# Ten contiguous pieces a layer for the weights of a six-layer transformer kernel on eight Trainium2 cores

## The chip, the cores and the metric

The kernel runs on all eight NeuronCores of one Trainium2 chip. Each core computes one of the eight sequences of the batch and no core talks to another. The metric is the device time of the slowest core in microseconds (us). Each core's span, from its first to its last instruction, is known as well.

## The reference

Input `x` is 8 x 256 x 128 (sequences, tokens, features). First comes an ordinary attention block (16 heads of 64) with residual and layer norm, then six layers, and last a second residual and layer norm. The change lies in the six layers, which are, in f32:

```
for i in range(6):
    x = attn_layer(shift_tokens(x), Wqkv[i], q_scale[i], k_scale[i], Wo[i]) + x
    x = ffn_layer(shift_tokens(x), ln_g[i], ln_b[i], W1[i], b1[i], W2[i], b2[i]) + x
```

`attn_layer` projects to q, k and v with a 128 x 3072 matrix, normalises and rotates q and k, lets each window of 32 tokens look at itself and at the window before it, and projects the 1024 features back to 128. `ffn_layer` is a layer norm, a 128 x 682 matrix, a gate, and a 341 x 128 matrix. So a layer needs 1536 KB of `Wqkv` and 1045 KB of all else.

## The kernel before, in words

The 256 tokens of a core are two tiles of 128, t = 0 and t = 1. Tile 1 runs behind tile 0 by a fixed lag, and the two overlap all through, across layers too. What each engine does, and in which order, is written as numbers: a layer has 8000 beats, tile 1 is `LAG` = 2524 beats late, and each step of each tile has its beat (`PROJECT_QK`, `SCORE`, `PV`, ...). `over_beats` (L156) counts through all beats once for each engine and emits a step where its beat comes up. Beats set only the order of an engine's instructions; when each runs is decided by semaphores.

TensorE (PE) has 2766 matmuls, in a layer and tile: `project_qk` (L565, psA and psB) and `project_v` (L574, psC), then transposes through `ident` (L580), `score` (L604), `weigh` (L623: weights times V), `project_out` (L640), `up` (L649) and `down` (L655).

V has a layout of its own for `weigh`. ScalarE stores V in `V[t]` (in `arena`), and DMAs issued on SyncE's queue (SP, in the profile SPq) copy it within the on-chip memory into `Vw[t]`, where each group of 32 tokens lies beside the group before it. `lay_out_v(l, 0)` (L369) is six DMAs of 128 KB; `cross_v(l)` (L358) brings the last 32 tokens of tile 0 to tile 1 in two DMAs of 64 KB; `lay_out_v(l, 1)` (L369, L371) is six of 128 KB and two of 64 KB. `weigh` waits for all of its tile's DMAs by `v_in[t]`, and `lay_out_v` waits for `v_stored[t]`, which ScalarE raises.

The weights of a layer stand in one half of a double buffer: `wqkv[:, l % 2]`, 12288 bytes in each of 128 partitions, and `rest[:, l % 2]`, 8360 bytes in each (Wo, W1, W2). Before the layers start, SP loads those of layers 0 and 1. Later it issues, in one queue with V's transfers and in the order of the beats: `lay_out_v(l, 0)` at beat 3528; `load_rest(l + 1)` (L344) at beat 3112 of tile 1, which waits for `w2_done`, the last use of that half; `load_wqkv(l + 2)` (L341) at beat 3824 of tile 1, which waits until layer l's last projections are done (`proj_done`, `projv_done`); `cross_v(l)` at beat 4576 of tile 1; and `lay_out_v(l, 1)` at beat 5880 of tile 1, which is beat 404 of tile 0's next layer. SP runs its queue in order, so a wait holds up all behind it, and it does not wait for the landing of what it has issued. `rest` is loaded in this way for layers 2 to 5, in layers 1 to 4, and `wqkv` for layers 2 to 5, in layers 0 to 3.

The first `project_qk` of a layer waits for `wqkv_in`, and `project_out` for `rest_in`.

Of the kernel before, what the change touches and what calls it, by code (L numbers as in the profile page):

```python
# [24 lines left out]
INNER = HEADS * HEAD  # L25
PAIRS = HEADS // 2
HALF = INNER // 2
HALF_HEADS = HEADS // 2
HALF_PAIRS = PAIRS // 2
LAYERS = 6  # L30
# [25 lines left out]
WO, W1 = 0, PAIRS * DIM  # L56
W2 = W1 + 2 * FF
REST = W2 + len(FF_CHUNKS) * DIM

# [47 lines left out]
DEV_STEPS = (6456, 6616, 6632), (6576, 6640, 6808)  # L109
LAST_DEV_STEPS = (3672, 4360, 6808), (3408, 4664, 7576)  # L110
LAY_OUT_V = 3528, 5880
CROSS_V, NEXT_REST, NEXT_WQKV = 4576, 3112, 3824

def constants():

# [34 lines left out]
def need(eng, sem, value):  # L150

    if value > 0:
        eng.wait_ge(sem, value)


def over_beats(layer_beat, last_beats):  # L156

    for beat in range(LAYERS * BEATS + LAG + BEATS):
        for t in range(TILES):
            n = beat - LAG * t  # L160
            if 0 <= n < LAYERS * BEATS:
                layer_beat(n // BEATS, t, n % BEATS)
            elif LAYERS * BEATS <= n < LAYERS * BEATS + BEATS:
                last_beats(t, n % BEATS)


def postln_kernel(nc, d, out):
    ctx = ExitStack()
    with ctx:
        def sb(name, shape, dt=F32):  # L170
            return ctx.enter_context(nc.sbuf_tensor(name, shape, dt))
# [4 lines left out]
        def sems(name):  # L176
            return [sem(f"{name}{t}") for t in range(TILES)]
# [20 lines left out]
        wqkv = sb("wqkv", [PARTS, 2, 3 * INNER])  # L198
        rest = sb("rest", [PARTS, 2, REST])

# [63 lines left out]
        wqkv_in, rest_in = sems("wqkv_in"), sems("rest_in")  # L264
# [20 lines left out]
        gates_done, factors_done, gelu_done, hid_done, w2_done, y_out = (sems(n) for n in ("gates_done", "factors_done", "gelu_done", "hid_done", "w2_done", "y_out"))  # L285
# [32 lines left out]
        @block.sync  # L318
        def _(sp):
            sp.dma_start(xT, d["x"]).then_inc(x_in, 16)  # L320

            def load_qkw(part):
                pairs = slice(QKW_PARTS[part], QKW_PARTS[part + 1])
                sp.dma_start(qkw[:, pairs], d["qkw"][:, pairs]).then_inc(qkw_in[part], 16)

            def load_values(h):
                at = slice(HALF * h, HALF * h + HALF)
                sp.dma_start(vw[:, at], d["vw"][:, at]).then_inc(vw_in[h], 16)

            load_qkw(0)  # L330
            load_qkw(1)
            load_values(0)
            load_qkw(2)
            load_qkw(3)
            sp.dma_start(lw, d["lw"]).then_inc(lw_in, 16)
            load_values(1)
            for dst, name in ((centre, "centre"), (ident, "ident"), (band, "band"), (rotary, "rotary")):
                sp.dma_start(dst[:], d[name]).then_inc(consts_in, 16)

            def load_wqkv(l):  # L340
                sp.dma_start(wqkv[:, l % 2, :], d["wqkv"][l]).then_inc(wqkv_in[l % 2], 16)  # L341

            def load_rest(l):
                sp.dma_start(rest[:, l % 2, :], d["rest"][l]).then_inc(rest_in[l % 2], 16)  # L344

            for l in range(2):
                load_wqkv(l)
                load_rest(l)
                if l == 0:
                    sp.dma_start(scales[:].rearrange("p l n -> p (l n)"), d["scales"].partition_broadcast(PARTS)).then_inc(scales_in, 16)  # L350

            def cross_v(l):

                sp.wait_ge(cleared, 1)
                need(sp, pv_done[1], 2 * l)
                sp.wait_ge(v_stored[0], 2 * l + 2)
                for a in range(2):
                    sp.dma_start(Vw[1][HEAD * a:HEAD * a + WINDOW, 0, a], V[0][PARTS - WINDOW:PARTS, a]).then_inc(v_in[1], 16)  # L358

            def lay_out_v(l, t):  # L360

                sp.wait_ge(cleared, 1)
                if t == 0:
                    need(sp, pv_done[0], 2 * l)
                sp.wait_ge(v_stored[t], 2 * l + 2)
                for a in range(2):
                    at = HEAD * a
                    for i in range(1, BLOCKS):
                        sp.dma_start(Vw[t][at:at + LOOK, i - 1 + t, a], V[t][WINDOW * (i - 1):WINDOW * (i + 1), a]).then_inc(v_in[t], 16)  # L369
                    if t == 1:  # L370
                        sp.dma_start(Vw[1][at + WINDOW:at + LOOK, 0, a], V[1][0:WINDOW, a]).then_inc(v_in[1], 16)  # L371

            def beat(l, t, s):
                if s == LAY_OUT_V[t]:
                    lay_out_v(l, t)
                if t == 1 and s == CROSS_V:
                    cross_v(l)
                if t == 1 and s == NEXT_REST and 1 <= l < LAYERS - 1:
                    for k in range(TILES):
                        sp.wait_ge(w2_done[k], l)  # L380
                    load_rest(l + 1)
                if t == 1 and s == NEXT_WQKV and l < LAYERS - 2:
                    for k in range(TILES):
                        sp.wait_ge(proj_done[k], 4 * l + 4)
                        sp.wait_ge(projv_done[k], 2 * l + 2)
                    load_wqkv(l + 2)

            over_beats(beat, lambda t, s: None)

            for t in range(TILES):  # L390
                sp.wait_ge(y_out[t], 1)
                sp.dma_start(out[tokens(t), :], yo[t][:, :]).then_inc(y_stored[t], 16)
            for t in range(TILES):
                sp.wait_ge(y_stored[t], 16)
# [42 lines left out]
        def _(pe):  # L437
# [118 lines left out]
            def project_qk(l, t, j):  # L556

                if j == 0:
                    for k in range(t + 1):
                        pe.wait_ge(xs_ready[k], l + 1)  # L560
                    pe.wait_ge(wqkv_in[l % 2], 16 * (l // 2 + 1))
                elif j >= 2:
                    pe.wait_ge(sin_done[t], 4 * l + j - 1)
                at = j % 2 * INNER + j // 2 * HALF
                nc.tensor.matmul(psAB[t][j % 2][:, :], XS[:, l, tokens(t)], wqkv[:, l % 2, at:at + HALF], start=True, stop=True).then_inc(proj_done[t], 1)  # L565
# [67 lines left out]
            def project_out(l, t, h):  # L633
                _, _, stored, n = turn_at(l, t, f"C{h}")
                if h == 0:
                    pe.wait_ge(rest_in[l % 2], 16 * (l // 2 + 1))
                    pe.wait_ge(turn_c_stored[t], len(TURNED_IN_C) * (l + 1))
                pe.wait_ge(stored, n + 1)
                for c in range(HALF_PAIRS * h, HALF_PAIRS * h + HALF_PAIRS):
                    mm = nc.tensor.matmul(psC[t][:, 0:128], rest[:, l % 2, WO + DIM * c:WO + DIM * c + DIM], cT[t][:, c, :], start=c == 0, stop=c == PAIRS - 1)  # L640
                if h == 1:
                    mm.then_inc(wo_done[t], 1)
# [495 lines left out]
def layouts(i):  # L1138

    w = {k: np.asarray(v) for k, v in i.items()}  # L1140

    def by_pair(a):
        return a.transpose(2, 0, 1).reshape(DIM, PAIRS, PARTS)

    qk = np.stack([by_pair(w["L0_attn_q_w"]), by_pair(w["L0_attn_k_w"])], 2)
    chunks = [(k * FF + off, m) for k in range(2) for off, m in FF_CHUNKS]
    b1 = np.concatenate([padded(w["L0_ffn_b1"][:, at:at + m].T) for at, m in chunks], 1)
    params = np.concatenate([
        w["L0_attn_q_b"].reshape(PAIRS, PARTS).T, w["L0_attn_k_b"].reshape(PAIRS, PARTS).T, w["L0_attn_l_b"].T,
        w["L0_ffn_ln_g"].T, w["L0_ffn_ln_b"].T, w["L0_ffn_b2"].T, b1], 1)  # L1150
    h = HEAD // 2
    scales = np.stack([x for s in (w["L0_ffn_q_scale"], w["L0_ffn_k_scale"]) for x in (s, np.concatenate([s[:, h:], s[:, :h]], 1))], 1)
    rest = []
    for l in range(LAYERS):
        wo = w["L0_ffn_Wo"][l].reshape(PAIRS, PARTS, DIM).transpose(1, 0, 2).reshape(PARTS, PAIRS * DIM)
        w2 = np.concatenate([padded(w["L0_ffn_W2"][l, off:off + m]) for off, m in FF_CHUNKS], 1)
        rest.append(np.concatenate([wo, w["L0_ffn_W1"][l], w2], 1))
    shared = {
        "qkw": qk, "vw": w["L0_attn_v_w"].transpose(2, 0, 1).reshape(DIM, INNER),
        "lw": w["L0_attn_l_w"].reshape(DIM, PAIRS, PARTS).transpose(2, 1, 0),  # L1160
        "vb": w["L0_attn_v_b"].reshape(INNER), "params": params, "scales": scales.reshape(-1),
        "wqkv": w["L0_ffn_Wqkv"], "rest": np.stack(rest),
    }
    return {k: np.ascontiguousarray(v) for k, v in {**shared, **constants()}.items()}

# [14 lines left out]
```

## Time and profile before

| | us |
|---|---|
| median of 3 runs | 312.41 |
| the three runs | 311.53, 312.41, 313.92 |
| the profiled execution, its own time | 314.3 |
| its span, slowest core (core 6) | 312.5 |
| spans of cores 0 to 7 | 307.9, 307.0, 307.8, 307.9, 310.4, 309.2, 312.5, 309.5 |

The time of the profiled execution is 1.8 us over its longest span. The profile is of core 6, but the other cores' traces are there too, and several rows below are of cores 4 and 7. In a row, `<-` after a number names what ended an engine's idle time; "issue" is time in which the engine waited for nothing that the profile shows. The DMA views list packets by queue: q1 carries what SP issues, and q8, of kind "instruction", carries 16 KB packets, 22 on a core (0.36 MB).

### The profile page before, as it was taken

To read this page: it belongs to the slowest core of one execution; us is meant where nothing else is said; L and a number is where in the kernel's file an instruction comes from. 1 tells how busy PE (TensorE), PEld (TensorE's weight loads), DVE (VectorE), ACT (ScalarE), POOL (GpSimd) and SP (SyncE) were. 2 spreads that over 40 slices of the span, in tenths; PEclk is the share of its full clock that TensorE was granted. 3 is DMA by queue.
4 is the path that set the end of the run, shared out by engine and by line. 5 is a ranking of instruction groups with operands and counts; after the bars stand their busy time and mean duration, and the time that the engine had idled before them with its cause. 6 is when DMAs were issued, how large, how long until landed. Compare 5 with 4: busy or idle time off the path is not lost.

```text
span 312.5 us, 7341 instructions; the slowest of 8 cores (307.0 to 312.5 us)
## 1 busy us (share of the span) xinstructions
PE 279.5 (89%) x2766; PEld 192.4 (62%) x2766; DVE 225.9 (72%) x539; ACT 216.0 (69%) x527; POOL 132.9 (43%) x137
## 2 busy tenths in 40 slices
PE   8999997995899998999978999989999899998842
PEld 5565572565675577755667556866568665586632
DVE  2268637993579996699947889767897679996424
ACT  2489824792469885698946799676997669875362
POOL 9300093973005782067730368602687016780000
PEclk9999999997899999999999999999999999999965
DMA  6999000366000847006490035920254001340000
GB/s 125 374 276 322 35 0 2 101 188 150 3 2 1 236 152 191 2 2 192 133 253 6 0 95 158 286 43 0 67 191 120 2 2 40 79 110 14 2 0 17
DMA packets 10981, 30.99 MB, mean 99 GB/s; under 512 B 2113, under 2 KB 3137, under 8 KB 9410
## 3 DMA queue, kind: packets, MB, share of 16 engines
q1 hardware_dynamic: 10800, 30.48, 33.9%
q8 instruction: 22, 0.36, 0.5%
q14 instruction: 13, 0.11, 0.1%
q10 hardware_dynamic: 146, 0.04, 0.1%
HBM read 19.37 MB, written 0.13 MB: 62 GB/s over the span
## 4 chain that ended last, share of the span: by engine, by line
PE 70%; DVE 7%; ACT 6%; issue 6%; DMA 5%; SPq 5%; POOL 1%; ACTq 0%; DVEq 0%; POOLq 0%
PE psT L580 10%; PE psA L565 7%; PE psC L640 7%; PE psC L574 5%; PE psB L565 5%; DMA Vw<-arena 4%; PE psC L655 4%; PE psA L649 3%; PE psB L623 3%; PE psA L604 3%; PE psB L649 3%; PE psC L482 3%; PE psC L580 2%; SPq L369 2%; PE psA L623 2%
## 5 line engine op out<-in xcount | busy, mean ns | idle before, releaser
L412 POOL TENSOR_TENSOR arena<-arena 128x512 f32<-128x512 f32 x48 | 61.1, 1273 | 91.3 <-DVE arena L1015 90.7
L423 POOL TENSOR_TENSOR arena<-arena,rn 128x512 f32<-128x512 f32 x48 | 49.8, 1043 | 21.4 <-DVE rn L1032 20.0
L580 PE MATMUL psT<-ident,arena 128*128 128x128 f32 x288 | 44.0, 280 | 6.4 <-issue 4.8
L580 PEld LDWEIGHTS psT<-ident,arena 128*128 128x128 f32 x288 | 33.7, 143 | 20.1 <-issue 14.0
L809 ACT COPY kT<-psT 64x512 f32<-64x512 f32 x48 | 27.9, 580 | 11.0 <-PE psT L580 10.9
L702 ACT ACT_TABLE_LOAD x25 | 32.1, 1283 | 2.2 <-issue 1.7
L1021 DVE TENSOR_REDUCE n<-arena 128x8 f32<-128x512 f32 x48 | 31.4, 675 | 0.3 <-ACT arena L792 0.3
L565 PE MATMUL psA<-wqkv,XS 128*128 128x512 f32 x48 | 25.6, 616 | 4.7 <-issue 3.2
L792 ACT ACTIVATE arena<-psA 128x512 f32<-128x512 f32 x24 | 14.2, 592 | 17.9 <-PE psA L565 17.4
L640 PE MATMUL psC<-arena,rest 128*128 128x128 f32 x192 | 26.1, 293 | 0.0
L565 PE MATMUL psB<-wqkv,XS 128*128 128x512 f32 x48 | 25.2, 606 | 0.4 <-DVE arena L1015 0.4
L640 PEld LDWEIGHTS psC<-arena,rest 128*128 128x128 f32 x192 | 24.8, 203 | 0.2
L574 PE MATMUL psC<-wqkv,XS 128*128 128x512 f32 x48 | 24.6, 593 | 0.0
L815 ACT ACTIVATE arena<-arena 128x512 f32<-128x512 f32 x24 | 15.2, 633 | 11.5 <-DVE arena L1043 11.4
L1013 DVE TENSOR_TENSOR arena<-psA,tables 128x512 f32<-128x512 f32 x24 | 16.5, 687 | 8.1 <-ACT arena L792 8.1
L801 ACT COPY arena<-psT 128x512 f32<-128x512 f32 x24 | 14.1, 589 | 8.1 <-PE psT L580 8.1
L408 POOL TENSOR_TENSOR tables<-rotary,scales 128x512 f32<-128x512 f32 x6 | 7.4, 1268 | 28.7 <-DVE Vs L903 28.7
L1067 DVE TENSOR_TENSOR XR<-psC,XS 64x128 f32<-64x128 f32 x24 | 6.9, 289 | 16.4 <-PE psC L640 16.2
L821 ACT COPY arena<-psT 128x512 f32<-128x512 f32 x24 | 14.1, 589 | 6.4 <-PE psT L580 6.3
L1049 DVE TENSOR_REDUCE sums<-arena 128x8 f32<-128x512 f32 x24 | 16.4, 683 | 2.5 <-ACT arena L815 2.3
L792 ACT ACTIVATE arena<-psB 128x512 f32<-128x512 f32 x24 | 14.3, 597 | 4.2 <-PE psB L565 3.5
L1013 DVE TENSOR_TENSOR arena<-psB,tables 128x512 f32<-128x512 f32 x24 | 16.5, 686 | 0.3
(121 smaller groups left out, 604.1 us busy)
## 6 DMA issues: line engine op xcount, KB each, us to landing
wqkv<-wqkv_dram SPq DMA_DIRECT2D x6, 1536.0 KB, 9.1
Vw<-arena SPq DMA_DIRECT2D x72, 128.0 KB, 2.5
rest<-rest_dram SPq DMA_DIRECT2D x6, 1045.0 KB, 6.0
Vw<-arena SPq DMA_DIRECT2D x24, 64.0 KB, 6.3
scales<-scales_dram SPq DMA_DIRECT2D x1, 768.0 KB, 18.3
arena<-vw_dram SPq DMA_DIRECT2D x2, 256.0 KB, 7.7
arena<-qkw_dram SPq DMA_DIRECT2D x1, 512.0 KB, 8.2
arena<-lw_dram SPq DMA_DIRECT2D x1, 512.0 KB, 9.1
```

What stands on the lines that cost most here:

```text
L412: nc.gpsimd.tensor_tensor(qs[t][j], qs[t][j], qc[t][j % 2], ALU.add).then_inc(added[t], 1)
L423: nc.gpsimd.tensor_tensor(heads(qs[t][j]), heads(qs[t][j]), rn[t][:, HALF_HEADS * j:HALF_HEADS * j + HALF_HEADS].unsqueeze(2) .to_broadcas ...
L565: nc.tensor.matmul(psAB[t][j % 2][:, :], XS[:, l, tokens(t)], wqkv[:, l % 2, at:at + HALF], start=True, stop=True).then_inc(proj_done[t], 1)
L574: nc.tensor.matmul(psC[t][:, :], XS[:, l, tokens(t)], wqkv[:, l % 2, at:at + HALF], start=True, stop=True).then_inc(projv_done[t], 1)
L580: mm = nc.tensor.transpose(bank[:, 128 * c:128 * c + 128], source[:, 128 * c:128 * c + 128], ident[:, :])
L640: mm = nc.tensor.matmul(psC[t][:, 0:128], rest[:, l % 2, WO + DIM * c:WO + DIM * c + DIM], cT[t][:, c, :], start=c == 0, stop=c == PAIRS - 1)
L649: mm = nc.tensor.matmul(psAB[t][1 - k][0:m, 128 * c:128 * c + 128], rest[:, l % 2, at:at + m], xg[t][:, :], start=True, stop=True)
L702: nc.scalar.preload_act_table_set(name)
L792: nc.scalar.activation(squares[t][j % 2], psAB[t][j % 2][:, :], ACT.Square).then_inc(squared[t], 1)
L809: last = nc.scalar.copy(kT[t][rows, chunks, a, front[t]:front[t] + PARTS], source[rows])
L1013: nc.vector.tensor_tensor(heads(qc[t][j % 2]), heads(bank[:, :]), cos.unsqueeze(1).to_broadcast([PARTS, HALF_HEADS, HEAD]), ALU.mult).then ...
L1021: nc.vector.tensor_reduce(n2[t][:, HALF_HEADS * j:HALF_HEADS * j + HALF_HEADS], heads(squares[t][j % 2]), AX.X, ALU.add).then_inc(summed[t ...
```

## The change

The two loads of a layer become ten. `wqkv` goes in six pieces of 512 columns (2048 bytes a partition), `rest` in four of 512, 512, 682 and 384 columns. Each piece is a DRAM tensor of its own, so that a piece of one layer is one contiguous stretch (256 KB for `wqkv`'s). The amounts are the same. SP issues `rest`'s four pieces at beats 1500 to 2850 of tile 0 of the layer that uses them (not of the layer ahead), and `wqkv`'s six at beats 1900 to 3900 of tile 1. The two waits of PE ask for 16 per piece.

```diff
+WQKV_CUTS = range(0, 3 * INNER + 1, HALF)
+REST_CUTS = (0, W1 // 2, W1, W2, REST)
+WQKV_PARTS, REST_PARTS = len(WQKV_CUTS) - 1, len(REST_CUTS) - 1
...
-CROSS_V, NEXT_REST, NEXT_WQKV = 4576, 3112, 3824
+CROSS_V = 4576
+LOAD_REST = (1500, 1950, 2400, 2850)
+LOAD_WQKV = (1900, 2300, 2700, 3100, 3500, 3900)
...
-            def load_wqkv(l):
-                sp.dma_start(wqkv[:, l % 2, :], d["wqkv"][l]).then_inc(wqkv_in[l % 2], 16)
-
-            def load_rest(l):
-                sp.dma_start(rest[:, l % 2, :], d["rest"][l]).then_inc(rest_in[l % 2], 16)
+            def load_wqkv(l, i):
+                at = slice(WQKV_CUTS[i], WQKV_CUTS[i + 1])
+                sp.dma_start(wqkv[:, l % 2, at], d[f"wqkv{i}"][l]).then_inc(wqkv_in[l % 2], 16)
+
+            def load_rest(l, i):
+                at = slice(REST_CUTS[i], REST_CUTS[i + 1])
+                sp.dma_start(rest[:, l % 2, at], d[f"rest{i}"][l]).then_inc(rest_in[l % 2], 16)
 
             for l in range(2):
-                load_wqkv(l)
-                load_rest(l)
+                for i in range(WQKV_PARTS):
+                    load_wqkv(l, i)
+                for i in range(REST_PARTS):
+                    load_rest(l, i)
...
-                if t == 1 and s == NEXT_REST and 1 <= l < LAYERS - 1:
+                if t == 0 and s in LOAD_REST and l >= 2:
                     for k in range(TILES):
-                        sp.wait_ge(w2_done[k], l)
-                    load_rest(l + 1)
-                if t == 1 and s == NEXT_WQKV and l < LAYERS - 2:
+                        sp.wait_ge(w2_done[k], l - 1)
+                    load_rest(l, LOAD_REST.index(s))
+                if t == 1 and s in LOAD_WQKV and l < LAYERS - 2:
                     for k in range(TILES):
                         sp.wait_ge(proj_done[k], 4 * l + 4)
                         sp.wait_ge(projv_done[k], 2 * l + 2)
-                    load_wqkv(l + 2)
+                    load_wqkv(l + 2, LOAD_WQKV.index(s))
...
-                    pe.wait_ge(wqkv_in[l % 2], 16 * (l // 2 + 1))
+                    pe.wait_ge(wqkv_in[l % 2], 16 * WQKV_PARTS * (l // 2 + 1))
...
-                    pe.wait_ge(rest_in[l % 2], 16 * (l // 2 + 1))
+                    pe.wait_ge(rest_in[l % 2], 16 * REST_PARTS * (l // 2 + 1))
```

Only SP's queue has another order. This is layer 1 in it before: six DMAs for V of tile 0, `rest` of layer 2, `wqkv` of layer 3, the crossing (32x512), and V of tile 1.

```order
L369 DMA Vw<-arena 64x512 [waits v_stored0,pv_done0,cleared]
L369 DMA Vw<-arena 64x512 x5
L344 DMA rest<-rest_dram 128x2090 [waits w2_done1,w2_done0]
L341 DMA wqkv<-wqkv_dram 128x3072 [waits proj_done1,projv_done1,projv_done0,proj_done0]
L358 DMA Vw<-arena 32x512 [waits v_stored0,pv_done1,cleared]
L358 DMA Vw<-arena 32x512
L369 DMA Vw<-arena 64x512 [waits v_stored1,cleared]
```

And this is layer 1 in it now, up to the first transfers of layer 2.

```order
L378 DMA Vw<-arena 64x512 [waits v_stored0,pv_done0,cleared]
L378 DMA Vw<-arena 64x512 x5
L347 DMA wqkv<-wqkv_dram 128x512 [waits proj_done1,projv_done1,projv_done0,proj_done0] x6
L367 DMA Vw<-arena 32x512 [waits v_stored0,pv_done1,cleared]
L367 DMA Vw<-arena 32x512
L378 DMA Vw<-arena 64x512 [waits v_stored1,cleared]
L378 DMA Vw<-arena 64x512 x2
L380 DMA Vw<-arena 32x512
L378 DMA Vw<-arena 64x512 x3
L380 DMA Vw<-arena 32x512
L351 DMA rest<-rest_dram 128x512 [waits w2_done1,w2_done0] x2
L351 DMA rest<-rest_dram 128x682 [waits w2_done1,w2_done0]
```

`rest` moved from ahead of `wqkv` to behind V of tile 1. The six pieces of `wqkv` stand in one run, where the one DMA stood: directly behind V of tile 0 and directly ahead of the crossing, with no transfer of V between them.

## Rows read from the trace of the kernel before

**Rows 1.** The cores: span and mean granted TensorE clock.

```profile
core 4: 310.4 us, clock 0.974
...
core 6: 312.5 us, clock 0.968
core 7: 309.5 us, clock 0.980
```

**Rows 2.** The page, the chain that ended last on core 6, by engine.

```profile
PE 70%; DVE 7%; ACT 6%; issue 6%; DMA 5%; SPq 5%; POOL 1%; ACTq 0%; DVEq 0%; POOLq 0%
```

**Rows 3.** Timeline of PE on core 6, layers 1 and 4: start, us, what.

```profile
102.10 1.10 PE L565 MATMUL psA<-wqkv,XS 128*128 128x512 f32 x2 [0.64 <-issue]
...
124.38 1.08 PE L623 MATMUL psA<-Vw,arena 128*32 128x128 f32 x32 [0.26 <-DMA Vw<-arena]
125.43 0.93 PE L649 MATMUL psA<-xg,rest 128*128 128x128 f32 x6
...
224.37 1.10 PE L565 MATMUL psA<-wqkv,XS 128*128 128x512 f32 x2 [0.64 <-issue]
...
246.32 1.08 PE L623 MATMUL psA<-Vw,arena 128*32 128x128 f32 x32
247.70 0.93 PE L649 MATMUL psA<-xg,rest 128*128 128x128 f32 x6 [0.30 <-DVE xg L1072]
```

**Rows 4.** Timeline of SP's queue on core 6, layer 1 and the start of layer 2's.

```profile
110.28 0.33 SPq L341 DMA_DIRECT2D wqkv<-wqkv_dram  x1
110.71 2.99 SPq L358 DMA_DIRECT2D Vw<-arena  x2
...
118.29 0.59 SPq L371 DMA_DIRECT2D Vw<-arena  x1
140.72 3.67 SPq L369 DMA_DIRECT2D Vw<-arena  x6
```

**Rows 5.** The chain on core 4: three layers' same matmuls, and a stall.

```profile
127.93 0.86 PE psB L565 x2
...
157.51 2.32 issue
...
170.85 0.86 PE psB L565 x2
...
210.96 0.86 PE psB L565 x2
```

**Rows 6.** The same on core 7.

```profile
128.57 0.86 PE psB L565 x2
...
158.15 1.04 issue
...
169.96 0.86 PE psB L565 x2
```

**Rows 7.** The chain on core 6: an earlier stall.

```profile
72.15 3.13 issue
```

**Rows 8.** Core 6, stretch 76 to 82 us: busy times, clock, DMA share, GB/s.

```profile
76.00:82.00 6.00, 6.00 (x36) 5.39 (x39) 1.27 (x3) 2.59 (x6) 0.00 (x0) 0.58 0.01 2
```

**Rows 9.** DMA queues, core 4, 148.7 to 154.9: packets, MB, share of 16 engines.

```profile
q1 hardware_dynamic: 228, 1.69, 95.5%
```

**Rows 10.** DMA queues, core 4, 154.9 to 158.

```profile
q1 hardware_dynamic: 416, 0.67, 104.4%
q8 instruction: 1, 0.02, 2.6%
```

**Rows 11.** DMA queues, core 6, 71 to 74.

```profile
q1 hardware_dynamic: 424, 0.66, 102.4%
q8 instruction: 1, 0.02, 2.8%
```

**Rows 12.** DMA queues, core 6, 114 to 118.

```profile
q1 hardware_dynamic: 109, 1.34, 98.5%
```

**Rows 13.** DMA queues, core 6, 7 to 8: the first loads from DRAM.

```profile
q1 hardware_dynamic: 188, 0.40, 106.9%
```

More of the change, by code:

```diff
@@ L1157, in layouts @@
         rest.append(np.concatenate([wo, w["L0_ffn_W1"][l], w2], 1))
+    rest = np.stack(rest)
     shared = {
+        **{f"wqkv{i}": w["L0_ffn_Wqkv"][:, :, at:end] for i, (at, end) in enumerate(zip(WQKV_CUTS, WQKV_CUTS[1:]))},
+        **{f"rest{i}": rest[:, :, at:end] for i, (at, end) in enumerate(zip(REST_CUTS, REST_CUTS[1:]))},
         "qkw": qk, "vw": w["L0_attn_v_w"].transpose(2, 0, 1).reshape(DIM, INNER),
@@ L1161, in layouts @@
         "vb": w["L0_attn_v_b"].reshape(INNER), "params": params, "scales": scales.reshape(-1),
-        "wqkv": w["L0_ffn_Wqkv"], "rest": np.stack(rest),
     }
```

## Prediction

> **What bounds the kernel now.** I read the cores first. Core 6 sets the time with 312.5 us, core 4 has 310.4, core 7 309.5 [rows 1]. The profiled execution took 314.3, 1.8 over that span, and the median of the runs is 312.41: about core 4's 310.4 + 1.8 = 312.2. So I take it that the median run has what core 4 shows and not what core 6 alone shows. My sum is made on the profiled execution, core by core, and then set beside the median.
>
> The chain that ended last is 70% PE; DMA and SP's queue together are 10% of it [rows 2]. That 10% looks like the weights' cost: V's transfers of tile 1 stand in the chain behind the `wqkv` load. The timeline of PE says how much of it is real. On core 6 `weigh` of tile 1 starts 124.38 - 102.10 = 22.28 us after a fixed matmul in layer 1, 0.26 of it idle for `Vw`, and in layer 4, which loads no `wqkv`, 246.32 - 224.37 = 21.95 us after it. But the next step, `up` (L649), starts 125.43 - 102.10 = 23.33 us after it in layer 1 and 247.70 - 224.37 = 23.33 in layer 4 [rows 3]. The 0.33 us is swallowed by a wait for `xg` that was there anyway. V lands at the very edge of being needed, and at present that costs nothing.
>
> Where time is lost shows in the length of a layer. On core 4 the same two matmuls are 170.85 - 127.93 = 42.92 us apart over layer 2, and 210.96 - 170.85 = 40.11 over layer 3 [rows 5]. Both load `wqkv`. The 2.8 us between them hold a stall of PE of 2.32 us that waits for nothing in the program ("issue") [rows 5]; on core 7 it is 1.04 us, in a layer of 169.96 - 128.57 = 41.39 [rows 6]. Core 6 has a second one, 3.13 us at 72.15 in layer 0 [rows 7], after which its granted clock in 76 to 82 us is 0.58 of full speed while PE is busy all through [rows 8]: (1 - 0.58) x 6 = 2.5 us more, 5.6 in all.
>
> The DMA view names what PE waits for. Queue q8 brings packets of 16 KB of instructions, 22 on a core. On core 4 no q8 packet starts from 148.7 to 154.9, in which q1 is 95.5% busy with the `wqkv` load [rows 9]; one comes in the next 3.1 us [rows 10], and PE, which stood still from 157.51, goes on at 159.83. On core 6 one comes between 71 and 74 [rows 11], with the early stall around it. I read this so: a fetch that is asked for while a load is queued waits behind what the engine had been given before it. Twenty of the 22 fetches are asked for early enough that this is hidden; that of layer 2 comes just after SP has issued 1536 KB at once.
>
> The Trainium skill says otherwise in one respect ("DMA: Bandwidth & Descriptors", Queues, rings and completion order): each DMA engine takes turns between its queues packet by packet. By that rule a fetch would wait for one 12 KB packet, some half a microsecond, there would be no stall to win back, and the result would be the time before. The trace disagrees: a fetch-free stretch of 6.2 us at 95.5% [rows 9].
>
> **The change, part by part.**
>
> *Six issues in place of one, for `wqkv`.* The order has them where the one DMA stood. The one took SP 0.33 us [rows 4]. For a piece I take 0.5 us, between that and the 0.59 to 0.61 (3.67 / 6) of a transfer of V [rows 4]: 3.0 us, so V's ten DMAs are issued 2.7 us later. At best the two crossing DMAs, 2.99 us now [rows 4], get shorter again and give 1 us back. Issue is not what V waits for, though. The last of them is issued at 118.29 + 0.59 = 118.88 and `weigh` starts at 124.38, 5.5 us later [rows 3, 4], since 1 MB of V queues behind 1.5 MB of weights. 2.7 us of those 5.5 can be lost before V's landing moves. Cost 0. If that queue were not there it would be 2.7 - 0.3 = 2.4 us in each of layers 0 to 3.
>
> *Packets of 2 KB in place of 12 KB.* Here the landing could move. A 12 KB packet takes 4 us x 16 x 0.985 / 109 = 0.58 us on its engine, 0.096 per 2 KB [rows 12]. A packet of the first loads from DRAM, 0.40 MB / 188 = 2.1 KB on average, takes 1 x 16 x 1.069 / 188 = 0.091 [rows 13]. The V stretch on core 6 moves 0.66 MB, some 322 packets of 2 KB, the rest of the 424 being tiny: 3 x 16 x 1.024 / 322 = 0.153 us each [rows 11], but these go from on-chip memory to on-chip memory. There are 48 packets of 2 KB per engine, so the load takes 48 x (0.091 - 0.096) = -0.2 us at the one end and 48 x (0.153 - 0.096) = +2.7 at the other. I take the row of DRAM reads, to which they are nearest: 0, and 0.3 of a delay is hidden as above.
>
> The Trainium skill's rule speaks against the change here ("DMA: Bandwidth & Descriptors", Rules for kernel authors): at least 1 MiB per DMA for full bandwidth, small transfers put together. The trace of the first loads, DMAs of 64 to 512 KB one behind another, has 0.40 MB in 1 us [rows 13] against 1.34 in 4 us, 335 GB/s, for the 1.5 MB load [rows 12], so I expect nothing of it; by the rule V would land late, which is my second rival.
>
> *`rest` moved and cut.* Its four issues now follow V of tile 1 and stand ahead of V of tile 0 of the next layer. The `w2_done` they wait for is of layer l - 2, long past. They drain for some 5 us after V, that is from about 124 to 129 on core 6, and V of tile 0 is issued at 140.72 [rows 4]. `project_out` wants them later still. Cost 0. Whether they come in front of a fetch there I can't tell in each layer; the stall that core 6 had in layer 0 would be the price, 3.1 us. I take 0, since no layer shows a stall behind V of tile 1 now, where V's own packets stand in a fetch's way. The gain: `wqkv` no longer starts behind them, worth 0 since they had drained.
>
> *The loads before layer 0.* Twenty issues in place of four, some 8 us more of SP's time at 0.5 us, in a phase where SP has no other work until V of layer 0 at about 56 us. `scales` stands behind ten issues and the same bytes. Cost 0.
>
> *PE's waits* ask for larger numbers and are as many. Cost 0.
>
> *The fetch of instructions.* This is the term that carries. Of 1536 KB only what has been issued by then stands ahead of a fetch. When the fetch of layer 2 is asked for no row shows. It came late, so not before the load's issue, and it was served while V's packets still ran [rows 10], so before all of V was issued: I take 1.5 to 2.5 us after the load's issue. By then three or four of six pieces are issued, and one has drained: it waits for some 0.8 MB, at 1.69 MB / 6.2 us = 0.27 MB/us [rows 9] 3 us, in place of 1.5 MB and more, 5.6 us. That is 2.6 us earlier, about the 1.0 to 2.8 us that PE loses. Gain: core 4 gives back 42.92 - 40.11 = 2.8 us, core 7 41.39 - 40.11 = 1.3. In layer 0 the fetch that core 6 missed comes at the start of the load and has at most a piece or two ahead: 5.6 us less there, and its layer 2 stall too.
>
> *The sum*, in spans: core 4 310.4 - 2.8 = 307.6, core 7 309.5 - 1.3 = 308.2, core 6 312.5 - 5.6 - 1.7 = 305.2. The slowest is then core 7 with 308.2, and with 1.8 around it 310.0. The profiled execution thus loses 314.3 - 310.0 = 4.3 us, but the median of the runs, which I take to lack core 6's stall, loses 312.4 - 310.0 = 2.4. I give 310.1.
>
> **The rivals.**
>
> *The fetch waits as long as before.* If a fetch waits until the engines have nothing of q1 left, or if PE asks for it later than I think, all six pieces are ahead of it all the same. For it: the pieces stand in one run, at the same place, with the same bytes. Against: fetches do come in the middle of V's stretch, when V still has packets queued [rows 10, 11]. Then nothing moves, 312.4. Chance 0.22.
>
> *V lands late (slower).* The one mechanism is that `weigh` of tile 1 waits, in layers 0 to 3, for V behind a load whose 2 KB packets take longer. Its price is 4 x (delay - 0.3), and it decides from the point where that eats the 2.4 us won: a delay of 0.9 us, a packet of 0.096 + 0.9 / 48 = 0.115 us. For it: V is at the edge already [rows 3], and packets of that size take 0.153 in V's own stretch. Against: the first loads [rows 13]. At 0.153 it is 4 x (2.7 - 0.3) = 9.6 less 2.4, so +7.2, 319.6; at the middle, 0.124, 4 x (1.3 - 0.3) - 2.4 = +1.6, 314.0. Chance 0.13, for which I take 315.
>
> *More comes back than a layer-2 stall.* If the early stall of core 6 falls on some core in most runs, and the change ends it, the median loses 3 to 4 us: 308.8. For it: one core in eight had it in the one execution seen. Against: the runs' lowest is just 0.9 under the median. Chance 0.10.
>
> **How the numbers follow.** The likeliest case, the stall gone and V where it was, has 0.55 and 310.1, with a range of its own from 308.9 to 311.5 (which core is slowest, and a stall that is only shortened). About 1% (3.1 us, under 309.3 or over 315.5) is what a measurement here can tell from no change. Faster by over 1%: the third rival's 0.10 nearly whole, and 0.4 of the likeliest case, since its centre is only 0.8 from the bound: 0.09 + 0.22 = 0.31. Slower by over 1%: the second rival's upper half and what of it comes with no gain in fetches, 0.08. Within: 0.61. The range for 8 in 10 reaches from 308.6 to 313.8; it takes in the no-gain case and the lower half of V's delay.
>
> **What would show it.** In the profile after: the "issue" stall of PE near 157 us gone or under 1 us on all cores, and the layer between the same matmuls 40.1 us long there too; a q8 packet inside the stretch of the `wqkv` load in layer 2; `weigh` of tile 1 still 21.9 to 22.3 us after the first matmul of its layer; packets of `wqkv` near 0.1 us. The prediction is wrong if the stall stands where it was (first rival), if idle time before L623 released by `Vw` grows above 0.5 us in a layer (second), or if a new "issue" stall turns up where `rest` now drains.

## The result, and the profile after

The changed kernel takes 316.0 us (median of 20 runs, 312.23 to 319.67) against 312.5 for the kernel before on the same chip. The ratio is 1.0074, with a 95% interval of 1.0045 to 1.0103. It is taken over the runs that nothing disturbed, 14 of the 20 of the changed kernel, and so is smaller than that of the medians. The change made the kernel slower by 0.7%, where I had forecast 310.1 and a range up to 313.8.

The profile of the changed kernel, whose execution took 313.05 us, was taken on core 5. These are the cores (span and mean granted TensorE clock), to compare with [rows 1]:

```profile
core 4: 310.2 us, clock 0.979
core 5: 311.3 us, clock 0.968
core 6: 306.1 us, clock 0.980
core 7: 308.7 us, clock 0.982
```

The spread is what to see: 306.1 beside 311.3, and core 3 had 305.2. This one execution is no slower than the profiled one before. The time is that of the slowest of eight cores, and over the same 14 runs the cores of the changed kernel have a mean span of 309.15 us and a slowest of 312.7; before, over 21 runs of a later session, 308.05 and 310.8. Of the 1.9 us on the slowest core, 1.1 are a higher mean and the rest is spread (standard deviation within a run 2.3 us, before 1.6).

The page's chain that ended last, by engine, answers [rows 2]:

```profile
PE 64%; SPq 10%; DMA 9%; DVE 6%; issue 5%; ACT 5%; POOL 1%; ACTq 0%; DVEq 0%; POOLq 0%
```

SP's queue and DMA went from 10% of the chain to 19%. Next the waits of PE on core 5 (us in total, times, longest), for `weigh` of tile 1:

```profile
PE psA L632 <- DMA Vw<-arena: 4.7, 4, 2.0
```

Four waits, one in each of layers 0 to 3. On core 6 before it was 0.26 in layer 1 [rows 3]. In the mean of the eight cores `weigh` waited 3.1 us for V in the whole execution, and 0.7 before. The chain on core 5 shows what a layer then takes, as [rows 5] did:

```profile
127.38 0.86 PE psB L574 x2
...
155.97 6.60 DMA Vw<-arena
...
171.64 0.86 PE psB L574 x2
...
211.84 0.86 PE psB L574 x2
```

171.64 - 127.38 = 44.26 us for layer 2, against 40.11 for one with no loss; layer 3 has 40.20. What stands in it is now V's transfer and no "issue" stall. The timeline of PE in that layer, and two stretches of the same core (us, busy of each engine, granted clock, DMA share, GB/s):

```profile
162.61 1.94 PE L632 MATMUL psA<-Vw,arena 128*32 128x128 f32 x32 [1.99 <-DMA Vw<-arena]
164.47 1.65 PE L658 MATMUL psA<-xg,rest 128*128 128x128 f32 x6
```

```profile
158.00:162.00 4.00, 1.82 (x38) 1.18 (x35) 2.63 (x8) 2.01 (x7) 0.00 (x0) 0.97 1.03 212
162.00:169.00 7.00, 6.39 (x55) 5.91 (x56) 2.24 (x5) 3.02 (x7) 0.00 (x0) 0.53 0.19 68
```

PE was busy 1.82 of 4 us, waiting for V, and then had a granted clock of 0.53 over 7 us; it was at 1.2 GHz for nearly all of it, and `weigh` took 1.94 us in place of 1.08. So a wait of 2 us made the layer 4.15 us longer. Six of the eight cores had a stretch of lower clock within layers 0 to 3 in this execution, three before. It lasted 7 us on core 5 and half as long on the other five: core 1, with a wait of 2.5 us at the same place, has a granted clock of 0.76 over 162 to 169.

The stall I had counted on winning back is gone on most cores. Here is the DMA view of core 0 from 148 to 155.9 us, where the last piece of `wqkv` lands; q8's one packet in it starts at 155.3:

```profile
q1 hardware_dynamic: 1074, 1.90, 96.4%
q8 instruction: 1, 0.02, 1.0%
```

That by itself is not new: before, q8's packet also started ahead of the last of `wqkv` on six cores of eight, by 0.6 to 0.8 us on five of them. What moved is its time. Counted from the start of `weigh` of tile 0 in layer 2, it starts after 4.6 us in the mean of eight cores, and before after 6.8. I had forecast 2.6 us earlier. The idle time of PE released by nothing, near 157 us, is 1.4 on core 4 and at most 0.4 on the others; it was 1.0 to 2.6 on seven.

Last, SP's queue on core 5 in layer 1, as in [rows 4]:

```profile
106.28 2.80 SPq L347 DMA_DIRECT2D wqkv<-wqkv_dram  x6
109.20 1.17 SPq L367 DMA_DIRECT2D Vw<-arena  x2
110.48 1.83 SPq L378 DMA_DIRECT2D Vw<-arena  x3
...
114.84 0.58 SPq L380 DMA_DIRECT2D Vw<-arena  x1
115.52 2.56 SPq L351 DMA_DIRECT2D rest<-rest_dram  x4
```

The six issues take 2.80 us, and the crossing 1.17 in place of 2.99. And `rest` is issued 0.1 us behind V's last transfer, when V has over 5 us to go: V landed at 121.1.

The mean over eight cores of what each layer took beyond 40.11 us, from the chains and timelines of one execution each, tells where the losses lie (for layer 0 from the last `project_qk` of tile 1 to that of the next layer):

| us beyond 40.11 | layer 0 | layer 1 | layer 2 | layer 3 |
|---|---|---|---|---|
| before | 0.78 | 0.00 | 2.38 | 0.07 |
| changed | 0.72 | 0.84 | 1.30 | 0.42 |

In layer 2 the mean loss fell by 1.1 us, though the mean stall fell by 1.6. The stall had hidden that V was late there: before, V of tile 1 landed 12.18 us after `weigh` of tile 0 in the mean of eight cores, and in a layer without loss `weigh` of tile 1 starts after 11.48. With the stall gone, this lateness shows as a wait.

### The profile page after: what moved, and what is told of

Its sections match the earlier page's. It is cut to its first block, busy times and chain, and to the rows that moved or that the text cites. A ratio compares the mean times of both kernels' runs of the same rounds, so it can differ in the third digit from the quotient of the medians.

```text
span 311.3 us, 7441 instructions; the slowest of 8 cores (305.2 to 311.3 us)
## 1 busy us (share of the span) xinstructions
PE 279.1 (90%) x2766; PEld 192.3 (62%) x2766; DVE 225.9 (73%) x539; ACT 216.7 (70%) x527; POOL 132.8 (43%) x137
## 4 chain that ended last, share of the span: by engine, by line
PE 64%; SPq 10%; DMA 9%; DVE 6%; issue 5%; ACT 5%; POOL 1%; ACTq 0%; DVEq 0%; POOLq 0%
DMA Vw<-arena 8%; PE psT L589 7%; PE psA L574 7%; PE psC L649 5%; PE psC L583 5%; PE psB L574 5%; SPq L378 5%; PE psC L664 4%; PE psA L658 4%; PE psB L658 3%; SPq L347 3%; PE psC L491 3%; PE psB L632 3%; PE psA L613 3%; PE psA L632 2%
## 5 line engine op out<-in xcount | busy, mean ns | idle before, releaser
L589 PE MATMUL psT<-ident,arena 128*128 128x128 f32 x288 | 43.0, 277 | 1.5 <-DVE arena L1070 1.0
L649 PE MATMUL psC<-arena,rest 128*128 128x128 f32 x192 | 24.5, 281 | 0.0
L649 PEld LDWEIGHTS psC<-arena,rest 128*128 128x128 f32 x192 | 23.3, 191 | 0.3
L824 ACT ACTIVATE arena<-arena 128x512 f32<-128x512 f32 x24 | 15.2, 633 | 11.5 <-DVE arena L1052 11.4
L810 ACT COPY arena<-psT 128x512 f32<-128x512 f32 x24 | 14.1, 589 | 8.1 <-PE psT L589 8.1
L632 PE MATMUL psA<-Vw,arena 128*32 128x128 f32 x384 | 13.8, 287 | 5.4 <-DMA Vw<-arena 4.7
L1088 DVE SCALAR_TENSOR_TENSOR hid<-psB,cols,gate 128x128 f32<-128x128 f32 (+1 forms) x36 | 10.4, 343 | 10.1 <-PE psB L658 7.0
```

Of the source, the lines that this page charges most:

```text
L589: mm = nc.tensor.transpose(bank[:, 128 * c:128 * c + 128], source[:, 128 * c:128 * c + 128], ident[:, :])
L632: mm = nc.tensor.matmul(heads(psAB[t][h][WINDOW * i:WINDOW * i + WINDOW, 128 * c:128 * c + 128]), PT[t][:, HALF_PAIRS * h + c, WINDOW * i: ...
```

## The experiments

The theories: A, packets of 2 KB make the `wqkv` load longer and V late; B, `rest` queued behind V of tile 1 slows V's landing; C, SP's longer issue delays V. To tell them apart I read, from the landing records of each trace, how long after the last of `wqkv` the last of V of tile 1 lands. All medians stand beside the kernel before on the same chip.

**Undo one part: `rest` back in its place.** The six pieces stay.

```diff
-REST_CUTS = (0, W1 // 2, W1, W2, REST)
+REST_CUTS = (0, REST)
...
-LOAD_REST = (1500, 1950, 2400, 2850)
+NEXT_REST = 1800
...
-                if t == 0 and s in LOAD_REST and l >= 2:
+                if t == 1 and s == NEXT_REST and 1 <= l < LAYERS - 1:
                     for k in range(TILES):
-                        sp.wait_ge(w2_done[k], l - 1)
-                    load_rest(l, LOAD_REST.index(s))
+                        sp.wait_ge(w2_done[k], l)
+                    load_rest(l + 1, 0)
```

> The changed kernel with rest as it was: one load a layer, ahead of wqkv's six pieces, as in the kernel before. Measured so far: before 312.5, changed 316.0. Theory A (packets of 2 KB make the wqkv load longer, V of tile 1 lands late): stays slow, 315 to 317, and the waits of weigh for Vw in layers 0 to 3 stay at 1 to 3 us a core. Theory B (rest behind V of tile 1 slows V's landing): back to 311 to 312, the waits gone. Theory C (SP's longer issue delays V): slow, as A.

Measured: 312.18 us beside 313.39, ratio 0.998 (0.994 to 1.002). The slowdown went with `rest`, as B had it. A and C as sole causes fall. But B also had the waits gone, and they were not: in the profiled execution `weigh` waited 1.6 us a core for V, against 3.1 in the changed kernel and 0.7 before. V landed 11.94 us after `weigh` of tile 0 in the mean of layers 0 to 3, against 11.58 before. The layer-2 stall was 1.2 us in the mean, against 1.8 before.

**Do that part alone: `rest` cut and moved, `wqkv` one DMA.**

```diff
...
-                if t == 1 and s == NEXT_REST and 1 <= l < LAYERS - 1:
+                if t == 0 and s in LOAD_REST and l >= 2:
                     for k in range(TILES):
-                        sp.wait_ge(w2_done[k], l)
-                    load_rest(l + 1)
+                        sp.wait_ge(w2_done[k], l - 1)
+                    load_rest(l, LOAD_REST.index(s))
...
```

> The kernel before with only rest cut in four and moved behind V of tile 1; wqkv stays one DMA of 1536 KB. Theory A and C: like before, 312 to 313, with the issue stall of layer 2 still there. Theory B: slow, 315 to 316.

Measured: 314.56 beside 313.39, ratio 1.0077 (1.0036 to 1.0118), the same as the whole change. V lands behind `wqkv` by these times (mean of eight cores, us):

| | layer 0 | layer 1 | layer 2 | layer 3 |
|---|---|---|---|---|
| before | 4.70 | 4.63 | 4.53 | 4.29 |
| rest alone | 4.51 | 5.49 | 5.43 | 5.44 |
| rest moved, not cut | 4.97 | 5.51 | 5.51 | 5.12 |
| rest alone, waiting for V | 4.75 | 4.51 | 4.80 | 4.88 |
| changed | 5.05 | 5.06 | 4.26 | 5.22 |
| changed, rest waiting for V | 4.90 | 4.25 | 4.06 | 4.14 |

In layer 0 no `rest` stands behind V, and with `rest` alone nothing happened there. In layers 1 to 3 it does, and V needs 1.0 us more in the mean. In the changed kernel it is less, 0.4 us in the mean of these layers and nothing in layer 2. The landings tell which part of V is slowed: with `rest` alone the 145th of V's 160 landings comes 3.6 us behind `wqkv` in layer 1, as before, and the last 5.5 in place of 4.6. From the 145th to the last it takes, in the mean of layers 1 to 3 and eight cores:

| us | 145th to last |
|---|---|
| before | 1.1 |
| `rest` back in its place | 1.1 |
| `rest` alone | 2.0 |
| `rest` moved, not cut | 1.5 |
| `rest` alone, waiting for V | 1.3 |
| changed | 1.6 |
| changed, `rest` waiting for V | 1.1 |

The last of V is what is slowed, in each kernel that has `rest` right behind it. Part of this comes back, as `wqkv` itself lands 0.3 us sooner where `rest` is not ahead of it: measured from `weigh` of tile 0, V is 0.5 us later in layers 1 to 3 with `rest` alone, and 0.2 in the changed kernel. These are means of one execution each. How these tenths add up to the whole slowdown is not worked out here. On core 6 of this run it cost `weigh` in layer 1:

```profile
121.61 1.93 PE L628 MATMUL psA<-Vw,arena 128*32 128x128 f32 x32 [1.63 <-DMA Vw<-arena]
123.48 1.65 PE L654 MATMUL psA<-xg,rest 128*128 128x128 f32 x6
```

The expectation also had the stall of layer 2 stay. It fell to 0.9 to 1.6 us on seven cores. In the kernel before, the last of `rest` landed 0.4 to 1.5 us after `wqkv` had been issued on five cores in layer 2, so it still stood ahead of the load and the fetch. That this is the reason was not tested.

**`wqkv` in four DMAs of large packets.** Rows of 12288 bytes, 32 partitions each.

```diff
-                sp.dma_start(wqkv[:, l % 2, :], d["wqkv"][l]).then_inc(wqkv_in[l % 2], 16)
+                for i in range(WQKV_PARTS):
+                    rows = slice(32 * i, 32 * i + 32)
+                    sp.dma_start(wqkv[rows, l % 2, :], d["wqkv"][l, rows]).then_inc(wqkv_in[l % 2], 16)
...
```

> The kernel before with wqkv in four DMAs of 32 partitions, rows of 12288 bytes as before: more issues, packets as large as before. Theory A: not slower, 310 to 312.5; if what has been issued by then stands ahead of an instruction fetch, the layer-2 stall shrinks to under 1 us and it is 1 to 2 us faster. Theory C: slower by the longer issue (three more DMAs, 1.5 us), 314 to 316.

Measured: 319.29, ratio 1.022 (1.015 to 1.029). My expectation was wrong: `wqkv` landed 1.0 us later than before in the mean of layers 0 to 3 (8.0 against 7.0 after `weigh` of tile 0), and the layer-2 stall was 2.5 to 3.6 us on all cores. A cut into DMAs of 32 partitions is worse than none. In the trace a 12 KB packet took 0.91 us in it in the mean, against 0.68 before; why, was not taken further. As a test of A it says nothing.

**One DMA in packets of 2 KB.** The source lies as the six pieces, the place is as before.

```diff
-                sp.dma_start(wqkv[:, l % 2, :], d["wqkv"][l]).then_inc(wqkv_in[l % 2], 16)
+                sp.dma_start(wqkv[:, l % 2, :].rearrange("p (i n) -> p i n", n=HALF), d["wqkv"][l].rearrange("i p n -> p i n")).then_inc(wqkv_in[l % 2], 16)
...
```

> The kernel before with wqkv still one DMA in the same place, but its source laid out as the six pieces, so that it travels in 2 KB packets. Theory A: V late, 314 to 318, and with all 1.5 MB issued at once the layer-2 issue stall stays if a fetch waits for all that is issued (318), or goes if it waits for a number of packets (315). Theory C: like before, 312.5.

Measured: 316.22 beside 313.39, ratio 1.0084 (1.0035 to 1.0133). V landed 0.4 us later in the mean of layers 0 to 3 (11.97 us after `weigh` of tile 0 against 11.58). So A holds for some tenths of a us, and in this form the small packets alone make the kernel 0.8% slower. The stall of layer 2 was 1.3 to 3.7 us, 2.1 in the mean, against 1.2 with the same packets in six DMAs. The profiled execution took 317.84 us, more than the median, and one core had the 3.7; without it the mean is 1.9. What shortens a fetch's wait is therefore not that the packets are small. My reading is that it gets shorter when less has been issued by then.

**The change, with `rest` held back until V has landed.**

```diff
                 if t == 0 and s in LOAD_REST and l >= 2:
+                    sp.wait_ge(v_in[1], 16 * V_LOADS[1] * l)
```

> The changed kernel, with SP waiting for the landing of V of tile 1 (v_in) before it issues rest's four pieces. In the changed kernel V of tile 1 lands 5.1, 4.3 and 5.2 us behind the last of wqkv in layers 1 to 3, against 4.6, 4.5 and 4.3 before. Theory B (rest queued behind V slows V's landing): that distance falls to 4.3 to 4.8 in layers 1 to 3 and the time to 310 to 312.5, since the issue stall stays away. Theory D (the pieces of wqkv alone do it): 314 to 316 as the changed kernel.

Measured: 311.8 beside 313.2, ratio 0.994 (0.990 to 0.998). One wait turns the change from 0.7% slower to 0.6% faster, within what theory B had it at. V's distances are in the table: 4.25, 4.06 and 4.14 us in layers 1 to 3. The layer-2 stall did not stay away altogether: it was 0.7, 1.7 and 1.5 us on three cores, 0.6 in the mean of eight, and core 2 had the early stall of [rows 7], 3.1 us. SP's queue on core 0 of this run:

```profile
114.29 0.60 SPq L380 DMA_DIRECT2D Vw<-arena  x1
120.10 2.74 SPq L351 DMA_DIRECT2D rest<-rest_dram  x4
```

**The same wait with `rest` alone moved.** The same edit, made on the second experiment.

```diff
                 if t == 0 and s in LOAD_REST and l >= 2:
+                    sp.wait_ge(v_in[1], 16 * V_LOADS[1] * l)
```

> Only rest cut and moved (wqkv one DMA), with the same wait for v_in ahead of it. Without the wait it was 314.6, and V landed 5.4 us behind wqkv in layers 1 to 3. Theory B: 4.3 to 4.7 us, time 310.5 to 312.5. If instead what matters is that rest is no longer ahead of wqkv (all cores then load wqkv at the same moment), it stays at 314 to 315 and V's distance at 5.4.

Measured: 314.16 beside 313.2, ratio 1.0026 (0.9986 to 1.0066). V's distance fell to 4.5 to 4.9 us, not quite to what it was before, and the time came closer to before without a clear verdict. Two of its eight cores had the early stall of [rows 7] in the profiled execution (3.3 and 4.0 us in layer 0, where no `rest` is loaded).

**The move without the cut.** The kernel before, with one DMA of 1045 KB behind V of tile 1.

```diff
-CROSS_V, NEXT_REST, NEXT_WQKV = 4576, 3112, 3824
+CROSS_V, NEXT_REST, NEXT_WQKV = 4576, 1500, 3824
...
-                if t == 1 and s == NEXT_REST and 1 <= l < LAYERS - 1:
+                if t == 0 and s == NEXT_REST and l >= 2:
                     for k in range(TILES):
-                        sp.wait_ge(w2_done[k], l)
-                    load_rest(l + 1)
+                        sp.wait_ge(w2_done[k], l - 1)
+                    load_rest(l)
```

> The kernel before with rest moved behind V of tile 1 as one DMA of 1045 KB, not cut. Cut and moved it gave 314.6 and V's landing 5.4 us behind wqkv's. If the place matters and not the cut: 314 to 315.5, V's distance 5.2 to 5.6 us in layers 1 to 3. If the cut into small packets matters: 312 to 313 and 4.3 to 4.7 us.

Measured: 314.02 beside 312.8, ratio 1.0049 (1.0019 to 1.0080), distances 5.51, 5.51 and 5.12 us. The place does it, without the cut.

**More instructions on PE before the layers.** This tests what the layer-2 stall is: 96 waits, then 192, that are always fulfilled.

```diff
+            for _ in range(96):
+                pe.wait_ge(warm_cleared, 1)
             for t in range(TILES):
                 deviations(0, t)
```

> The kernel before with 96 waits that are always fulfilled added on PE before the layers (nothing else changes; they cost some us there). If the stall of layer 2 is PE's fetch of its next 256 instructions held up by the wqkv load, the fetch is asked for 96 instructions earlier in each layer, some 1.5 to 2 us: the stall near the end of layer 2's load shrinks or goes on most cores, and layer 0, 1 or 3 may get one. If the stall belongs to the place in the program (a semaphore, a buffer), it stays: 1.8 us on average at the same matmul of layer 2.

Measured (one execution each; 317.83 and 322.49 us with the added instructions): with 96 the stall of layer 2 is gone on five cores, and on three it is there, 2.1 to 3.2 us, at a transpose 23 matmuls earlier in the layer than in the kernel before. Layers 0, 1 and 3 got none. Core 0:

```profile
157.55 0.66 PE L582 MATMUL psT<-ident,arena 128*128 128x128 f32 x4
161.41 0.66 PE L582 MATMUL psT<-ident,arena 128*128 128x128 f32 x4 [3.20 <-issue]
161.90 1.33 PE L642 MATMUL psC<-arena,rest 128*128 128x128 f32 x7
```

```diff
+            for _ in range(192):
+                pe.wait_ge(warm_cleared, 1)
```

> As the one before with 192. By the fetch theory the stall of layer 2 is gone there altogether, and where it turns up again it is at another matmul; by the theory of a place in the program it is where it was.

With 192 no core has a stall in layer 2, and seven have one in layer 1, at another transpose: 1.8 and 2.3 us on cores 1 and 7, 0.6 to 1.0 on five. Core 7:

```profile
126.77 0.38 PE L595 MATMUL psB<-band_h,ident_h 128*128 128x512 bf16 x1
129.47 1.09 PE L582 MATMUL psC<-ident,arena 128*128 128x128 f32 x4 [2.32 <-issue]
```

A stall that moves with the count of instructions is no stall of the program's place: it is the fetch. The count says so exactly. The traces hold 5732 instructions of PE in the kernel before, 5780 with the 96 waits and 5828 with the 192, so two waits make one record. Counted along PE, weight loads and matmuls alike, the stall of layer 2 comes at record 2748 in the kernel before and again at 2748 with 96 waits, though that is another matmul; the early stall of core 6 comes at 956, which is 7 x 256 before it, and the stall of layer 1 with 192 waits at 1981, which is 3 x 256 - 1 before it.

**No weights in front of V at all.** `wqkv` of layer l + 1 is issued when V of tile 1 of layer l - 1 has landed; `rest` is where it was before the change.

```diff
...
-LOAD_WQKV = (1900, 2300, 2700, 3100, 3500, 3900)
+LOAD_WQKV = (500, 550, 600, 650, 700, 750)
...
-                if t == 1 and s in LOAD_WQKV and l < LAYERS - 2:
+                if t == 0 and s in LOAD_WQKV and 1 <= l < LAYERS - 1:
+                    sp.wait_ge(v_in[1], 16 * V_LOADS[1] * l)
                     for k in range(TILES):
-                        sp.wait_ge(proj_done[k], 4 * l + 4)
-                        sp.wait_ge(projv_done[k], 2 * l + 2)
-                    load_wqkv(l + 2, LOAD_WQKV.index(s))
+                        sp.wait_ge(proj_done[k], 4 * l)
+                        sp.wait_ge(projv_done[k], 2 * l)
+                    load_wqkv(l + 1, LOAD_WQKV.index(s))
```

> No weights in front of V of tile 1: wqkv's six pieces for layer l + 1 are issued once V of tile 1 of layer l - 1 has landed, rest is one load behind V of tile 0 as before. If the weights in front are what makes V late and the fetch of layer 2 late, weigh of tile 1 starts 11.5 us after that of tile 0 in all layers, the layer-2 stall is gone, all layers take 40.1 to 40.2 us on all cores, and the median is 308 to 309.5. If a fetch then stalls behind the weights in another layer, 311 or more, with an issue stall of 1 to 3 us between 75 and 85 or 155 and 165 us.

Measured: 307.71 us beside 313.2, ratio 0.983 (0.980 to 0.986), six runs within 307.2 to 307.94. This beats both kernels. The cores:

```profile
core 0: 304.3 us, clock 0.988
...
core 5: 305.2 us, clock 0.989
core 6: 304.2 us, clock 0.988
core 7: 306.1 us, clock 0.988
```

The spread is gone with the losses. `weigh` of tile 1 starts 11.5 us after that of tile 0 in layers 0 to 3 on every core, and layers 1 to 3 take 40.1 to 40.2 us.

**The same place, one DMA, no wait for V.** The kernel before, with this edit.

```diff
-CROSS_V, NEXT_REST, NEXT_WQKV = 4576, 3112, 3824
+CROSS_V, NEXT_REST, NEXT_WQKV = 4576, 3112, 500
...
-                if t == 1 and s == NEXT_WQKV and l < LAYERS - 2:
+                if t == 0 and s == NEXT_WQKV and 1 <= l < LAYERS - 1:
                     for k in range(TILES):
-                        sp.wait_ge(proj_done[k], 4 * l + 4)
-                        sp.wait_ge(projv_done[k], 2 * l + 2)
+                        sp.wait_ge(proj_done[k], 4 * l)
+                        sp.wait_ge(projv_done[k], 2 * l)
-                    load_wqkv(l + 2)
+                    load_wqkv(l + 1)
```

> The same place, but wqkv one DMA in 12 KB packets and no wait for V's landing, rest as before. Theory B says that what is queued behind V slows it by about 0.9 us, but V has 4 us to spare without weights ahead: 308 to 310. A stall of fetches behind the 1536 KB would show between 75 and 85 or 155 and 165 us and give 311 to 313.

Measured: 308.54 beside 313.2, ratio 0.985 (0.981 to 0.989). With no weights ahead of V the cut and the wait buy next to nothing. The expectation had V slowed by 0.9 us by what is queued behind it, and it was not. `wqkv` is issued 0.8 us behind V's last transfer in layers 0, 2 and 3, and V lands 2.1, 2.4 and 2.1 us after that transfer's issue; with the wait, where nothing is behind it, it is 2.1, 2.6 and 2.1. So a load right behind V does not slow it always. Where V was slowed, V itself stood behind `wqkv`.

## Why the prediction was wrong, point by point

*What bounds the kernel* held: V of tile 1 lands at the edge of need, and the largest loss is PE's stall of layer 2. Both losses vanish when the weights leave V's way, and the 40.11 us layer is then the rule.

*The fetch of instructions* held as a mechanism. The stall went from 1.8 us in the mean to 0.25, and it moves with the instruction count. My sum gave the whole gain to the six pieces. In fact they bring it to 1.2 us, `rest`'s move alone to 1.1, and the two together to 0.25 here and to 0.6 in the run with the wait. So "worth 0 since they had drained" was wrong as well. And the sum gave core 4 its whole 2.8 us back; what V's own lateness in layer 2 had behind the stall was not in it.

My use of the Trainium skill's rule ("DMA: Bandwidth & Descriptors", Queues, rings and completion order) was wrong. By that section an engine turns to another queue only after a whole packet, and such a packet is typically some 9 to 17 descriptors. I took it for one of the 12 KB rows that the profile lists, of which an engine has 128 / 16 = 8 per load. So the rule does not say that a fetch waits for one row, and the stall does not speak against it. How the rows were grouped, no run here shows.

*"`rest` moved and cut ... Cost 0"* is the step that failed. I asked only what `rest` would stand in front of, and found that V of tile 0 comes 16 us later. I did not ask what it would stand behind. V of tile 1 was still draining, at the edge of need, and its last landings take 0.4 to 0.9 us longer when `rest` is queued behind them. The term I put at nothing is worth 0.9% of the time by the run with `rest` back in its place, and 1.3% by the run with the wait, some 3 to 4 us. I had taken a queue for something in which what comes later cannot slow what comes first. Both experiments with the wait, and both without it, show that here it can. By which means the last of V is slowed is open. That the 16 engines do not finish V together, and those that are done go on to `rest`, would fit the landings and was not tested.

*"Packets of 2 KB ... I take 0"* was off by a small size. V landed 0.4 us later with them, in one DMA and in six with `rest` in its place (11.97 and 11.94 against 11.58 us). From the issue of `wqkv` to its last landing, in layers 0 to 3 and on eight cores, packets of 2 KB, some of V's among them, took 0.124 us in the changed kernel in the mean, against 0.113 for 2 KB of a packet of 12 KB before: 48 x 0.011 = 0.5 us, where I had -0.2. A short stretch shows something else. Core 1 from 66.5 to 70 us, the start of the load of layer 0, before and then changed:

```profile
q1 hardware_dynamic: 85, 1.04, 95.1%
```

```profile
q1 hardware_dynamic: 329, 0.61, 99.9%
```

That is 3.5 x 16 x 0.951 / 85 / 6 = 0.104 us per 2 KB before and, with 297 packets of 2 KB among the 329, 3.5 x 16 x 0.999 / 297 = 0.188 now, beyond my upper bound of 0.153. Yet the load as a whole, from its first issue to its last landing, became only 0.2 us longer (9.4 against 9.2 in the mean). Packets times their duration in one stretch did not give the length of the load; my three prices were taken from such stretches.

*Six issues in place of one* held: 2.8 us of SP (I had 3.0), 4.0 in layer 0 on core 5, given back in part by the crossing, and no slowdown in the first experiment, which has them. *The loads before layer 0* cost nothing either: its first `project_qk` into psB starts at 49.3 us in the mean, and before at 49.7.

*The second rival* had the right wait, in the right layers, and the right sign; it had 0.13. Its cause exists, as one DMA in 2 KB packets is 0.8% slower by itself, but it is not what made this change slow: six pieces with `rest` in its place are as fast as before. Its price was 4 x (delay - 0.3). Two things were missing in it. The first 0.6 to 0.7 us of delay are hidden, but after the wait of 2 us on core 5 PE was granted 0.53 of its clock for 7 us, which doubled the cost. And delays differ from core to core, while the time is that of the slowest of eight. The stall that went away was on seven cores; what came in its place is uneven, and with it the mean core is 1.1 us longer than before and the slowest 1.9.

*The first and the third rival.* The fetch did not wait as long as before, so the first is out. The third had the change end the early stall of [rows 7]. No core of the changed kernel's profile has it, but with the same six pieces core 4 has 2.0 us of it in the first experiment and core 2 has 3.1 in the one with the wait. So the cut does not end it, and the 5.6 us that my sum gave back on core 6 are not what the cut gives.

## What to carry to other kernels

Where a transfer is needed the moment it lands, look at what is queued behind it as well as at what is ahead, and let bulk loads wait for its landing; here that one wait was worth 1.3%. That was with 1536 KB ahead of the transfer; with none ahead, a load right behind it did no harm. Better still, issue what is needed a whole layer later after it, and not ahead of it: 1.7% on the kernel before. With several cores, weigh a loss by its spread too: here the mean core lost 1.1 us and the slowest 1.9.

## What the runs showed that was not expected

- The last 16 of V's 160 landings, in a queue behind 1536 KB, take 0.9 us longer with 1045 KB queued behind them in four DMAs, and 0.4 in one. With nothing ahead of V, 1536 KB right behind it did not slow it.
- A fetch of PE's instructions, one for each 256, waits behind what SP has issued: 2.1 us of stall behind one DMA of 1536 KB in 2 KB packets, 1.2 behind six that add up to it, and 2.5 to 3.6 where it comes in four DMAs of 32 partitions.
- DMAs of 32 partitions with rows of 12 KB brought the same 1536 KB 1.0 us later than one DMA of 128 partitions.
